# Sample indices from device memory into registers, one down sum moved ahead of unpacking, and four rescales left out

**Trace summary.** The page is one execution under the profiler, slowest core; times in us unless marked ns, Lnnn a source line. Parts: engine busy times, 40 slices in busy tenths (PEclk is TensorE's granted clock), DMA queues, the critical chain, the costliest instruction groups (busy, mean ns, idle before and its releaser), DMA issues.

```text
span 967.4 us, 12594 instructions
## 1 busy us (share of the span) xinstructions
PE 955.2 (99%) x4516; PEld 445.6 (46%) x4516; DVE 738.0 (76%) x948; ACT 379.8 (39%) x546; POOL 420.3 (43%) x369
## 2 busy tenths in 40 slices
PE   7998999999999999999999999999999999999998
PEld 7743444444444444444444444444444444444443
DVE  4978787777868778686877768687776868778546
ACT  2583453343434333333443333443333343433321
POOL 5568583442616344261534527144351724536000
PEclk9999999999999999999999999999999999999999
DMA  8401101110100111011011101101110010100013
GB/s 223 77 12 21 15 13 17 19 12 12 24 12 13 13 23 13 12 19 16 13 12 22 15 13 16 21 13 12 18 19 12 13 24 13 12 1 0 1 44 131
DMA packets 143360, 23.92 MB, mean 25 GB/s; under 512 B 138626, under 2 KB 138626, under 8 KB 143298
## 3 DMA queue, kind: packets, MB, share of 16 engines
q1 hardware_dynamic: 142290, 22.60, 13.4%
q0 software_dynamic: 384, 0.39, 0.2%
q10 hardware_dynamic: 624, 0.12, 0.1%
HBM read 18.89 MB, written 4.19 MB: 24 GB/s over the span
## 4 chain that ended last, share of the span: by engine, by line
PE 94%; ACT 2%; DVE 2%; issue 1%; DMA 0%; SPq 0%; DVEq 0%
PE bank L1078 30%; PE bank L1080 30%; PE bank L1079 30%; PE bank L1062 3%; DVE shifted L733 0%; ACT hidden L520 0%; ACT split L584 0%; DVE acc L873 0%; ACT hidden L525 0%; DMA split<-L_cond_weights 0%; ACT hidden L513 0%; DVE h_full L837 0%; DVE h_full L833 0%; ACT w_down L556 0%; DMA who_first<-itok_B 0%
## 5 line engine op out<-in xcount | busy, mean ns | idle before, releaser
L1078 PE MATMUL bank<-hidden,w_hi 128*128 128x512 f16 x888 | 337.6, 380 | 0.0
L1079 PE MATMUL bank<-hidden,w_hi 128*128 128x512 f16 x888 | 337.6, 380 | 0.0
L1080 PE MATMUL bank<-hidden,w_lo 128*128 128x512 f16 x888 | 337.6, 380 | 0.0
L873 DVE SCALAR_TENSOR_TENSOR acc<-bank,down_unit,acc 128x512 f32<-128x512 f32 x256 | 189.6, 741 | 83.7 <-PE bank L1080 82.4
L1078 PE MATMUL bank<-w_down,split 128*128 128x512 f16 x512 | 194.5, 380 | 2.8 <-DVE acc L873 2.8
L1080 PE MATMUL bank<-w_down,split 128*128 128x512 f16 x512 | 194.6, 380 | 0.0
L1079 PE MATMUL bank<-w_down,split 128*128 128x512 f16 x512 | 194.5, 380 | 0.0
L575 ACT ACTIVATE part<-part,gate_unit 128x512 f32<-128x512 f32 x90 | 64.8, 720 | 243.8 <-DVE part L850 243.8
L1078 PEld LDWEIGHTS bank<-hidden,w_hi 128*128 128x128 f16 x888 | 86.9, 98 | 111.1 <-ACT part L563 9.4
L850 DVE TENSOR_TENSOR part<-bank,part 128x1024 f32<-128x1024 f32 x90 | 109.2, 1213 | 34.9 <-PE bank L1080 33.4
L1080 PEld LDWEIGHTS bank<-hidden,w_lo 128*128 128x128 f16 x888 | 87.0, 98 | 105.3 <-issue 0.8
(11 more groups left out here) (95 smaller groups left out, 815.6 us busy)
## 6 DMA issues: line engine op xcount, KB each, us to landing
acc<-x SPq DMA_DIRECT2D x8, 512.0 KB, 5.7
packed<-L_ffn_gate_W_packed SPq DMA_DIRECT2D x64, 64.0 KB
packed<-L_ffn_up_W_packed SPq DMA_DIRECT2D x64, 64.0 KB, 2.0
packed<-L_ffn_down_W_packed SPq DMA_DIRECT2D x64, 64.0 KB, 2.3
out<-acc SPq DMA_DIRECT2D x16, 256.0 KB, 2.0
scales<-L_ffn_gate_scales SPq DMA_DIRECT2D x64, 4.0 KB
scales<-L_ffn_up_scales SPq DMA_DIRECT2D x64, 4.0 KB, 2.0
scales<-L_ffn_down_scales SPq DMA_DIRECT2D x64, 4.0 KB, 2.2
```

What stands on the lines that cost most here:

```text
L873: nc.vector.scalar_tensor_tensor(tile, down_bank(k), down_unit[:, u % 2:u % 2 + 1], tile, ALU.mult, ALU.add).then_inc(acc_done, 1)
L1078: nc.tensor.matmul(ps, a_hi, b_hi, start=(opens and n == 0), stop=False, skip_group_check=True)
L1079: nc.tensor.matmul(ps, a_hi, b_lo, start=False, stop=False, skip_group_check=True)
L1080: made = nc.tensor.matmul(ps, a_lo, b_hi_for_lo, start=False, stop=(n == len(terms) - 1), skip_group_check=True)
```

**Starting point.**

| | before |
|---|---|
| time, median of 3 | 969.85 us |
| the profiled execution: its own time, its span | 969.21 us, 967.4 us |
| TensorE busy | 955.2 us (99%) |
| VectorE, GpSimd, ScalarE busy | 738.0, 420.3, 379.8 us |
| TensorE busy in 90 to 130 us | 37.16 of 40 us |
| transfer of the indices in the chain of waits | 0.76 to 1.97 us |
| unit 2's second up product begins | 104.13 us |

**Task.**

```python
w = weights[conditions]                       # (32, 64, 64)
h = einsum('bct,bcd->bdt', x, w)              # conditioning
xt = h.reshape(2048, 512)
gate = einsum('th,nh->tn', xt, Wg)            # Wg, Wu, Wd: 4-bit codes times scales
up = einsum('th,nh->tn', xt, Wu)
inter = gelu_tanh(gate) * up
x = x + einsum('tn,hn->th', inter, Wd).reshape(32, 64, 512)
```

**Patch.** The sample index is loaded from the input in device memory straight into a register and bounded there; the small SBUF copy for it and its VectorE clamp go. `H_ORDER` is reordered, and with it the loads of `x`. The left blocks `B11` and `B21` of h are no longer rescaled in place: `T1`, `T3` and `T4` apply the factor in the same VectorE instruction. In VectorE's list `add_down(0, 5)` (unit 0's sixth down tile, added during unit 1) and `add_down(0, 6)` stand earlier, and the first half's factor is made before the up weights are unpacked. One small matmul that spreads the maximum of h moves into `hidden_tile`.

```diff
-H_ORDER = (4, 5, 0, 1, 6, 7, 2, 3)
+H_ORDER = (4, 5, 6, 7, 0, 1, 2, 3)
...
         def load_mix(sequencer, engine, b):
             tile, side = b // 2, b % 2
-            sample = sequencer.value_load(held_first[0:1, b:b + 1], min_val=0, max_val=SAMPLES - 1)
+            held_first = sequencer.alloc_register(f"sample{b}")
+            sequencer.load(held_first, itok.rearrange("(o b) -> o b", o=1)[0:1, b:b + 1])
+            sequencer.reg_alu(held_first, held_first, 0, ALU.max)
+            sequencer.reg_alu(held_first, held_first, SAMPLES - 1, ALU.min)
+            sample = sequencer.snap(held_first, min_val=0, max_val=SAMPLES - 1)
             engine.dma_start(mix[side * C:(side + 1) * C, tile, :],
...
         def _(sp):
-            sp.dma_start(who_first[:, :], itok.rearrange("(o b) -> o b", o=1)).then_inc(who_first_loaded, 16)
...
             load_x(nc.sync, 2)
-            sp.wait_ge(who_first_held, 1)
             for b in (8, 10):
                 load_mix(sp, nc.sync, b)
-            load_x(nc.sync, 0)
+            load_x(nc.sync, 3)
             load_scales(GATE)
             load_scales(UP)
             load_scales(DOWN)
-            load_x(nc.sync, 3)
+            load_x(nc.sync, 0)
...
-            act.wait_ge(who_first_held, 1)
             for b in (9, 11, 12, 13, 14, 15):
                 load_mix(act, nc.scalar, b)
...
             hidden_hi(0, B21)
-            weights_hi(0, UP, 1)
             keep_half(1, 1, 0)
             keep_half(1, 1, 1)
+            weights_hi(0, UP, 1)
             weights_hi(0, UP, 2)
...
             keep_half(1, 3, 1)
-            rescale(0, B11)
             down_hi(0, 0)
             down_hi(0, 1)
             gelu(0, C21)
             inter_hi(0, C11)
-            rescale(0, B21)
...
             gelu(1, C11)
-            rescale(1, B11)
             weights_hi(1, GATE, 3)
             hidden_hi(0, T3)
-            rescale(1, B21)
             gelu(1, C21)
...
         def _(dve):
-            dve.wait_ge(who_first_loaded, 16)
-            nc.vector.tensor_scalar(held_first[:, :], who_first[:, :], 0.0, float(SAMPLES - 1), ALU.max,
-                                    ALU.min).then_inc(who_first_held, 1)
...
+                nc.vector.tensor_scalar(h_negative[:, one], h_factor[:, one], -1.0, None, ALU.mult).then_inc(h_negative_done, 1)
...
                 if which == T1:
 
-                    dve.wait_ge(h_scaled_done[j], 3)
+                    dve.wait_ge(h_scaled_done[j], 2)
+                    dve.wait_ge(h_early_lo_done[j], 2)
+                    dve.wait_ge(h_negative_done, j + 1)
                     dve.wait_ge(h_lo_done[0], 6 if j else LATE[B22] + 1)
-                    nc.vector.tensor_tensor(t1, b12, b11, ALU.subtract).then_inc(t_done[j], 1)
+                    nc.vector.scalar_tensor_tensor(t1, b11, h_negative[:, one], b12, ALU.mult, ALU.add).then_inc(t_done[j], 1)
...
-                    nc.vector.tensor_tensor(t3, t2, b11, ALU.subtract).then_inc(t_done[j], 1)
+                    nc.vector.scalar_tensor_tensor(t3, b11, h_negative[:, one], t2, ALU.mult, ALU.add).then_inc(t_done[j], 1)
                 else:
                     dve.wait_ge(t_done[j], 2)
-                    dve.wait_ge(h_scaled_done[j], 4)
-                    nc.vector.tensor_tensor(t4, b21, t2, ALU.subtract).then_inc(t_done[j], 1)
+                    nc.vector.scalar_tensor_tensor(t4, b21, h_factor[:, one], t2, ALU.mult, ALU.subtract).then_inc(t_done[j], 1)
...
             largest_h(0, 2)
-            scale(0, GATE, 1)
             largest_h(0, 3)
             most_h(0)
+            scale(0, GATE, 1)
             turn(0, GATE, 1)
+            h_across(0)
             shift(0, UP, 0)
-            h_across(0)
             shift(0, UP, 1)
+            h_units(0)
             mask(0, UP)
             scale_units(0, UP)
-            scale(0, UP, 0)
-            h_units(0)
-            turn(0, UP, 0)
             hidden_lo(0, B11)
             hidden_lo(0, B21)
+            scale(0, UP, 0)
+            turn(0, UP, 0)
...
             inter_lo(1, C21)
+            add_down(0, 5)
             turn(1, UP, 1)
             shift(1, DOWN, 0)
             shift(1, DOWN, 1)
             mask(1, DOWN)
             scale_units(1, DOWN)
-            add_down(0, 5)
+            add_down(0, 6)
             difference_of(1, T1)
-            add_down(0, 6)
             inter(1, C12)
...
                 for kc in range(KC):
+                    if j == 1 and n == 1 and i == 0 and kc == 2:
+                        spread(h_largest[:, 0:1], 1, h_largest_done, 1, h_top_done)
...
             second_tile(1, 0)
-            spread(h_largest[:, 0:1], 1, h_largest_done, 1, h_top_done)
             second_tile(1, 1)
```

More of the change, by code:

```diff
@@ L139, in build @@
         h_factor = sb("h_factor", [P, 2], F32)
+        h_negative = sb("h_negative", [P, 2], F32)
         gate_unit = sb("gate_unit", [P, 2], F32)
@@ L145, in build @@
         warm = sb("warm", [3, P], F32)
-        who_first = sb("who_first", [1, B], I32)
-        held_first = sb("held_first", [1, B], I32)
         who = sb("who", [P, B], I32)
@@ L183, in build @@
         x_loaded = [sem(f"x_loaded{k}") for k in range(TT // 2)]
-        who_first_loaded = sem("who_first_loaded")
-        who_first_held = sem("who_first_held")
         who_loaded = sem("who_loaded")
@@ L209, in build @@
         h_factor_done = sem("h_factor_done")
+        h_negative_done = sem("h_negative_done")
         h_square_done = sem("h_square_done")
@@ L522, in rescale @@
             def rescale(j, which):
-                if which in (B11, B21):
-                    act.wait_ge(h_early_lo_done[j], 1 if which == B11 else 2)
                 nc.scalar.activation(raw_of(j, which), raw_of(j, which), ACT.Copy,
@@ L820, in difference_of @@
             def difference_of(j, which):
+                one = slice(j, j + 1)
                 b11, b12, b21, b22 = (raw_of(j, b) for b in (B11, B12, B21, B22))
```

**After the run.** Run time went up by 1.4%.

The changed kernel took 983.4 us (median of 4 runs, 982.16 to 984.61) against 970.17 us before (now the median of 4 runs): a ratio of 1.014, 95% interval 1.0124 to 1.0156. It is 13.2 us slower; 966.4 us was predicted.

A forecast was written before the change was run, and what follows sets the result against it. TensorE was taken to bound the kernel, busy 955.2 of 967.4 us, so only gaps could be won. Sum: 969.85 - 4.9 (middle gap) + 1 (bank) + 0.5 (start) = 966.4 us, range 963.5 to 970.0.

The forecast's parts named there:

- the start, and in it the size of a load: Before the first conditioning product: between 1 us won and 2 us of waiting, +0.5 us in the sum; loads 0.5 us longer.
- The strongest way to slower: Register loads of 2 us each delay ScalarE's issues by 9 us, its evictions too; end near 973 us; slower 0.15.
- the 4.9 us in the middle: Gap at 90.5 us: 2.84 us waiting for unit 0's sixth down add plus 2.1 us of lower clock, all winnable.
- Moving the indexed tiles second: Tiles 6 and 7 need four of six issues; with loads 0.5 us longer, the last lands 2.5 us later, TensorE waits 2.
- The first half: Gap at 90.5 us: the moved add would end near 89.4 us, before TensorE asks at 90.4.
- The second: All 4.9 us come back if unit 2's second up product, wanted near 99.2 us, holds; 0 to 1.5 us new waiting.
- three left-out rescales of 1.15 us: Two on ScalarE's chain before 54 us, one before the wait at 81 us: VectorE and GpSimd some 3 us earlier.
- the next wait behind the gap in the middle: Unit 2's second up product, at 104.13 us: its bank frees at 102.7, behind a turn waiting 3.45 us for GpSimd.

**Why the prediction was wrong: late samples, and a gap that only moved.**

**The main cause.** The change made TensorE wait at the start for samples whose index is now loaded from device memory into a register. With the short loads from the SBUF copy put back, and everything else of the change kept, the time fell from 983.4 to 974.09 us; with the loads from device memory alone put into the kernel before, it rose from 969.98 to 979.18 us. Both ways they cost 9.2 to 9.3 us. The rest is the new tile order, with its order of the x loads: with the old order put back as well, the time was 970.24 us against 970.18 us before, so the order costs about 4 us (974.09 against 970.24). Loads and order thus account for the 13.2 us measured. The first float16 product tells the same: it begins at 35.43 us before, 48.84 us after, 39.44 us with the short loads, 35.37 us with the short loads and the old order.

**The step that failed: the start, and in it the size of a load.** The prediction allowed 0.5 us more for each register load, from no row, and between 1 us won and 2 us of waiting at the start: +0.5 us in its sum. The first float16 product came 13.4 us later, and TensorE's waits for samples grew from 6.1 to 18.8 us. A load from device memory turned out to be two in a row, of the tensor's address and of the word: at best 0.85 and 0.48 us, against 0.29 us from SBUF. The Trainium skill ("Runtime: NRT & Kernel Launch", "The ~15µs preamble/postamble breakdown") gives the register loads that the runtime puts ahead of a kernel about 1.3 us and calls that one round trip to device memory. Here only the pair comes to that size (1.32 us at the least); a single load was shorter. And loads grew longer while the bulk transfers of x, scales and weights ran: one took 4.62 us. Summed over the six indices of ScalarE's queue the address loads took 10.3 us and the words 5.3 us. With the bulk transfers held back the six issues took 11.65 us, not 17.58; before they took 6.63 us. So about 5 us come from the longer loads by themselves and about 6 us from the traffic beside them. The queue issues in order, so each load delays every sample behind it.

**The strongest way to slower was named, with its end too low.** The prediction's other side was loads of 2 us each, ScalarE's issues 9 us later, and an end near 973 us. The loads averaged 2.6 us (15.6 / 6) and the issues grew by 11 us, so the mechanism was there, though slower was given 0.15. The end was 10 us higher. How 9 us of delay come to 973 us, 3 us above before, the prediction does not say; with the 4.9 us in the middle still counted as won it would be some 7 us for the start. TensorE had no other tile to do: tiles 6 and 7 stood next, and it waited 10.28 and 1.28 us for their samples. The last sample landed at 25.07 us, and with the short loads put back at 15.66 us. These 9.4 us on the work that stood next reached the end in full (9.3 us).

**Moving the indexed tiles second was priced only with the loads.** Without the slow loads it still costs about 4 us: tiles 6 and 7 waited 1.06 and 2.37 us for samples issued on the same 6.6 us schedule as before, because they were wanted four us earlier. The prediction counted when the transfers are issued and left out how long they take to land, 6.1 us in the median already before. With the last issued at 9.2 us, its sample lands near 15.5 us (an estimate from these two; 15.66 us with the short loads in the new order); the old order wanted it at 16.95 us, the new one from 13.4 us on.

**The 4.9 us of the gap in the middle.** The prediction took back a 2.84 us wait for a down add and 2.1 us of lower clock behind it, and expected 0 to 1.5 us of new waiting. The lower clock was counted too high: the timeline before has nine matmuls at the slow pace there, 1.7 us and not 2.1. The moved adds alone, in the kernel before, gave 971.23 against 969.98 us: nothing came back. The first half held, as the add was never waited for again. The second did not: TensorE arrived earlier at unit 2's second up product and stood 3.06 us there, for a VectorE multiplication that frees its bank and that stands behind a turn (a transpose) waiting 4.12 us for GpSimd (and TensorE stood 0.3 to 0.6 us for a low weight part), and the clock fell again, to 0.51 between 118 and 121.5 us in the changed kernel. Counted from the first float16 product, that up product began 68.70 us later before and 67.92 us later after the change: 0.8 us won. The old gap had its slow clock in that stretch, the new one has it behind (eight matmuls 0.43 us apart and not 0.216, 1.7 us), so nothing is left of the gain.

**Why GpSimd's list did not come earlier.** GpSimd's list, for which the turn at that gap waits, is itself started by an earlier turn on VectorE. The prediction took three left-out rescales of 1.15 us as 3 us on the chain that leads there. Seen from the first float16 product, the earlier turn began 53.21 us later before (88.64 - 35.43) and 53.79 us later after (102.63 - 48.84): 0.6 us later. Two of the rescales stood where ScalarE would have waited anyway: after the change it idled 2.11 us for a multiplication that itself waited for TensorE. The third did bring VectorE's next split pass (the low float16 part of a product) forward by 1.1 us (45.63 to 44.51 us from that product), but the pass ended where it had before. First the timeline before, then after, VectorE and GpSimd:

```profile
81.06 1.41 DVE L867 SCALAR_TENSOR_TENSOR split<-split,part 128x512 f16<-128x512 f16 x1 [1.94 <-ACT split L584]
79.79 2.13 POOL L422 TENSOR_TENSOR w_lo<-w_sum,w_hi 128x1024 f16<-128x1024 f32 x1
```

```profile
93.35 2.45 DVE L860 SCALAR_TENSOR_TENSOR split<-split,part 128x512 f16<-128x512 f16 x1 [0.90 <-ACT split L581]
93.13 2.12 POOL L421 TENSOR_TENSOR w_lo<-w_sum,w_hi 128x1024 f16<-128x1024 f32 x1
```

In both the pass ends 0.55 us after GpSimd's subtraction, whenever it began (so does the pass behind it), and that subtraction kept its place (it ends 46.49 and 46.41 us behind that product). The same pass takes 0.69 us when GpSimd is idle. The Trainium skill ("SBUF — State Buffer", "Who interferes with whom") says that a VectorE instruction with two SBUF inputs contends with a GpSimd instruction that reads SBUF; the trace agrees (0.69 us alone, 2.45 us beside it). So under 0.1 us of the three rescales was left, and the moved add, which now stands ahead of the turn, puts it 0.66 us later.

**What was right.** TensorE's own work did not change (955.2 and 956.3 us busy), only gaps could be won or lost, and the next wait behind the gap in the middle was the one that the prediction named.

**What to carry to other kernels.**

Before a copy into SBUF is replaced by register loads from device memory, count the loads in a row on one queue and ask what traffic runs beside them: here one small transfer and short SBUF loads became six pairs of loads in series on the queue that feeds the first work. A tile order must follow the order in which data lands, and not that in which it is issued; a tile moved forward is wanted earlier by the work that it overtakes. And a gap behind one wait is worth only the distance to the next wait: work out when the next one is released, and do not count relief on an engine whose next instruction waits for someone else.

**What the runs showed of the hardware.**

A register load from an input in device memory showed as two loads, one of the address and one of the word, 0.85 and 0.48 us at best. While bulk transfers ran an address load took up to 4.62 us; with SyncE's held back, 1.35 us at most (one run). A register load from SBUF took 0.28 to 0.48 us. A 128x512 float16 VectorE pass with two SBUF inputs took 0.69 us alone and up to 2.45 us beside a GpSimd subtraction of 128x1024, and ended about 0.55 us after it.
